# Expert answers written in token order from inside the expert phase, in a two-layer attention and mixture-of-experts kernel

## Chip, cores and metric

One core of a Trainium2 chip runs the whole program. The metric is the device time of one execution in microseconds, the median of several runs. The profile is of one further execution of the same program.

## What is computed

The input is 8 batches of 256 tokens with 128 channels. Each of two layers normalizes the tokens and adds to them a causal attention with 16 heads and a mixture of experts. Layer 0 routes with a capacity per expert; layer 1 sends every token to its two best of 8 experts (128 to 512 to 128 with GELU and biases) and adds their answers, weighted by a softmax over the two. The part that the change touches, cut from the reference:

```python
logits = xn @ router_w.T + router_b
top_w, top_idx = jax.lax.top_k(logits, TOP_K)
top_w = jax.nn.softmax(top_w.astype(jnp.float32), axis=-1)
out = jnp.zeros_like(x)
for e in range(NUM_EXPERTS):
    gate = jnp.sum(jnp.where(top_idx == e, top_w, 0.0), axis=-1)
    h = jax.nn.gelu(x @ up_w[e].T + up_b[e], approximate=False)
    h = h @ down_w[e].T + down_b[e]
    out = out + gate[:, None] * h
```

Here `x` is the normalized token of layer 1, which attention reads too.

## The kernel before, in words

All five engines run their own program in raw semaphore style. A plan written out in `attention_plan` (a list of items, each with a step t = 0 to 18 and a unit u = 0 to 11 inside it) sets the order of the work on every engine alike. A step works on four batches at once: projections (`qk`, `val`) of batch t, the row maxima of the scores (`nat` on TensorE, `max` on DVE, L1062) of batch t-1, transposed scores and exponentials (`st` L1516, `exp` on ACT L827) of t-2, and the product with the values (`pv`, L1538) and the output projection of t-3. The maxima of a half of the heads go through DRAM (`mrow`, SP's queue, L584 and L588) and the queries and keys too (`stack`, L557 to L577, loaded for the next step). Steps 0 to 7 begin the batches of layer 0, steps 8 to 15 those of layer 1. POOL adds the two halves of the rotary embedding (L734).

Layer 1's experts run in one phase, `moe`, behind step 14. In step 12 the slot of each of the 4096 (token, choice) rows in a list sorted by expert is worked out; the list is cut into 39 tiles of 128 rows, each of one expert. From there on:

- POOL scatters the normalized tokens into the list `xs` in DRAM, by 32 indirect DMAs (`scatter`, L745, two per plan item `scat`): 8 in step 12, 12 in step 13, 12 in step 14. Between them stand the rotations.
- In `moe`, TensorE first adds the experts' down biases: it transposes the gates (16 transposes, L1659), ACT copies them (L908), 16 small matmuls weight the bias rows (L1714), and DVE adds the results to X (L1307).
- SP loads `xs` in groups of four tiles (L614) and stores the answers `ysl` in list order (L620).
- For each tile, TensorE transposes the rows (`turn`, L1674), multiplies by the up weights (`up`, L1684) and the down weights (`down`, L1694). DVE copies the tile's weights out of EW by an expert number in a register (E_W1 L1287, E_W2 L1295), the up bias (L1290), the transposed rows out of PSUM (E_XT, L1292), and the answer out of PSUM (`evict`, L1303). ACT does the GELU (L919).
- Behind the phase, in step 15 and the start of step 16, POOL gathers the answers into token order by 32 indirect DMAs (`gather`, L754, plan items `back`), and DVE adds them to X with their weights (`add_experts`, L1329, plan items `yc`, at steps 15 to 18).

## Time and profile before

| | us |
|---|---|
| median of 3 runs | 565.89 |
| lowest and highest | 562.05, 566.07 |
| the profiled execution | 570.7 |
| its span in the trace | 568.8 |
| TensorE busy in it | 465.9 (82%) |
| DVE busy | 321.6 (57%) |
| ACT busy | 249.2 (44%) |
| POOL busy | 173.5 (31%) |

The profiled execution has a time of its own, 1.9 us more than its span. All positions (such as 474.8) are us from the start of that span. A busy time is a share of the whole span, so what one stretch is worth has to be read from that stretch. "remote" as the releaser of a wait means that the trace doesn't show who ended it, "issue" that the engine waited for nothing that the trace shows.

Steps 13 and 14 are the stretches 323.4 to 354.8 and 354.8 to 386.4; `moe` runs from 386.4 to 474.8, and its first tile's up matmuls start at 395.37. Step 15 is 474.8 to 529.3, step 16 529.3 to 545.3, and steps 17 and 18 end the span.

### The profile page before, as it was taken

The numbers are of one execution on the slowest core, as the hardware profiler recorded it, in microseconds if no ns is written. First come the engines' busy times: TensorE is split into PE (matmuls) and PEld (weight loads), VectorE is DVE, ScalarE is ACT, GpSimd is POOL, SyncE is SP. The second block draws the span as 40 slices with busy tenths as digits, with TensorE's granted clock in tenths as the row PEclk, the third lists the DMA queues.
The fourth block names the chain that finished last, engine by engine and source line by source line (L and its number), as shares of the span: only waits on it lengthen the run. The fifth ranks groups of instructions, "written<-read, shape, count | busy, mean of one in ns | idle before, by whom it ended". The sixth has DMA issues, their size and how long they took to land.

```text
span 568.8 us, 10264 instructions
## 1 busy us (share of the span) xinstructions
PE 465.9 (82%) x3503; PEld 346.7 (61%) x3503; DVE 321.6 (57%) x974; ACT 249.2 (44%) x564; POOL 173.5 (31%) x226
## 2 busy tenths in 40 slices
PE   2768899889999999899897976758999998424985
PEld 1645667577778687686565443426999996211542
DVE  5366621165688788688689543524566664211852
ACT  1811555445555554464454233313655554101552
POOL 5720200022544354354442471620000003773000
PEclk9999999989999999999999886957999999765997
DMA  5641313812332231023471130220121211421020
GB/s 149 174 107 42 106 48 111 252 62 63 112 99 78 59 116 55 21 76 120 124 203 54 60 100 30 80 88 1 57 75 58 57 52 43 127 53 32 4 62 18
DMA packets 51441, 45.89 MB, mean 81 GB/s; under 512 B 4968, under 2 KB 46464, under 8 KB 51392
## 3 DMA queue, kind: packets, MB, share of 16 engines
q1 hardware_dynamic: 47424, 35.54, 22.0%
q10 hardware_dynamic: 1728, 5.20, 3.0%
q0 software_dynamic: 2240, 4.53, 3.0%
q8 instruction: 27, 0.44, 0.3%
q14 instruction: 22, 0.18, 0.1%
HBM read 26.24 MB, written 19.01 MB: 80 GB/s over the span
## 4 chain that ended last, share of the span: by engine, by line
PE 45%; issue 26%; DVE 10%; another core or an unknown queue 5%; POOL 4%; ACT 4%; DMA 4%; SPq 1%; ACTq 0%; DVEq 0%; POOLq 0%
PE ps_P L1538 6%; PE ps_S L1516 6%; PE ps_N L1487 6%; PE ps_N L1483 4%; PE ps_M L1735 3%; DVE NM L1062 2%; PE ps_M L1581 2%; PE ps_M L1618 2%; POOL xs L745 2%; PE ps_P L1572 2%; DMA X<-in_L_attn_x 2%; PE ps_N L1728 2%; PE ps_S L1728 2%; DVE ROT L1091 1%
## 5 line engine op out<-in xcount | busy, mean ns | idle before, releaser
L1062 DVE TENSOR_REDUCE NM<-ps_N 128x2 f32<-128x512 f32 (+1 forms) x192 | 128.3, 682 | 93.1 <-remote 44.8
L827 ACT ACTIVATE PT<-ps_S 128x512 f32<-128x512 f32 x192 | 112.6, 593 | 144.2 <-PE ps_S L1516 82.0
L1487 PE MATMUL ps_N<-STK 96*128 96x256 f32 (+1 forms) x256 | 106.0, 458 | 0.0
L1516 PE MATMUL ps_S<-STK 100*128 100x128 f32 (+5 forms) x352 | 94.5, 344 | 4.4 <-ACT PT L827 3.2
L692 POOL TENSOR_SCALAR_AFFINE_SELECT PT<-PT 128x512 f32<-128x512 f32 x80 | 49.1, 637 | 145.1 <-ACT PT L827 145.1
L1483 PE MATMUL ps_N<-maskb,identb 128*128 128x256 bf16 (+1 forms) x192 | 63.7, 332 | 11.4 <-issue 9.0
L1516 PEld LDWEIGHTS ps_S<-STK 104*128 104x128 f32 (+1 forms) x352 | 62.4, 199 | 8.8 <-ACT PT L827 4.5
L1538 PE MATMUL ps_P<-PT,VA 128*32 128x256 f32 (+1 forms) x1024 | 62.5, 351 | 4.5 <-issue 4.0
L1487 PEld LDWEIGHTS ps_N<-STK 96*128 96x128 f32 x256 | 53.6, 210 | 5.0 <-issue 0.7
L734 POOL TENSOR_TENSOR ROT<-ROT 128x256 f32<-128x256 f32 (+1 forms) x16 | 11.3, 727 | 132.3 <-DVE ROT L1091 132.3
L1538 PEld LDWEIGHTS ps_P<-PT,VA 128*32 128x32 f32 x1024 | 28.6, 114 | 35.5 <-issue 22.1
L919 ACT ACTIVATE LATE<-ps_N,ucol 128x128 f32<-128x128 f32 x104 | 29.7, 370 | 19.0 <-PE ps_N L1684 19.0
L1483 PEld LDWEIGHTS ps_N<-maskb,identb 128*128 128x128 bf16 x192 | 20.3, 106 | 29.0 <-issue 19.6
L745 POOL DMA_INDIRECT xs<-XN,slot x32 | 31.0, 970 | 18.6 <-DVE slot L1252 9.5
L1513 PE MATMUL ps_S<-identb,maskb 128*128 128x256 bf16 (+1 forms) x72 | 25.1, 348 | 13.1 <-ACT PT L827 8.8
L1684 PE MATMUL ps_N<-LATE 128*128 128x128 f32 x208 | 30.0, 290 | 0.6 <-DVE LATE L1292 0.6
L1572 PE MATMUL ps_P<-WP,ONT 128*128 128x128 f32 x64 | 12.8, 330 | 20.4 <-issue 10.8
L1684 PEld LDWEIGHTS ps_N<-LATE 128*128 128x128 f32 x208 | 26.9, 202 | 1.6 <-DVE LATE L1287 0.9
L1572 PEld LDWEIGHTS ps_P<-WP,ONT 128*128 128x128 f32 x64 | 10.2, 223 | 23.9 <-issue 23.8
L1295 DVE COPY LATE<-EW 128x512 f32 x39 | 16.6, 427 | 13.7 <-PE ps_P L1694 7.3
L1341 DVE TENSOR_SCALAR LATE<-ps_M,consts 128x320 f32 x8 | 4.4, 551 | 33.1 <-PE ps_M L1735 33.1
L1114 DVE TENSOR_TENSOR MS<-ps_M,MS 8x256 fp32r<-8x256 f32 x32 | 13.1, 408 | 17.3 <-ACT MS L834 11.5
(197 smaller groups left out, 824.8 us busy)
## 6 DMA issues: line engine op xcount, KB each, us to landing
STK<-scr SPq DMA_DIRECT2D x96, 96.0 KB
scr<-XQ SPq DMA_DIRECT2D x24, 256.0 KB
ROT<-in_L_ffn_W SPq DMA_DIRECT2D x16, 256.0 KB, 3.1
EW<-in_moe ACTq DMA_DIRECT2D x8, 512.0 KB, 3.4
scr<-XQ SPq DMA_DIRECT2D x24, 128.0 KB
xs<-zero SPq DMA_DIRECT2D x1, 2496.0 KB, 11.0
LATE<-xs SPq DMA_DIRECT2D x9, 256.0 KB, 2.8
ysl<-LATE SPq DMA_DIRECT2D x9, 256.0 KB, 2.3
```

The source lines that it names most:

```text
L692: last = pool.affine_select(out=v, in_=v, compare_op=ALU.is_ge, fill=0.0, base=0, pattern=[[0, 4], [1, P]], channel_multiplier=-1)
L745: pool.indirect_dma_start(xs, bass.IndirectOffsetOnAxis(ap=slot[:, i, k:k + 1], axis=0), XN[:, i, :], None)\
L827: act.activation(PT[:, g, r, :], bank[s][:], ACT.Exp, scale=SCALE).then_inc(exp_ok, 1)
L919: act.activation(E_H[j % 2][:, P * m:P * (m + 1)], bank[UP_BANKS[j % 3]][:, P * m:P * (m + 1)], ACT.Gelu, bias=ucol[j % 2][:, m:m + 1]).th ...
L1062: dve.tensor_reduce(NM[b % 2][:, h, qt, :].rearrange("q (p c) -> q c p", p=2)[:, slots[0]:slots[-1] + 1, :], bank[s][:].rearrange("q (c p ...
L1483: mm(diag, identb[:], maskb[:, None, :].broadcast_to((P, many, P)), start=True, stop=False, skip_group_check=True)
L1487: last = mm(s[:, 2 * w_ * i:2 * w_ * (i + 1)], stk[0:QK_ROWS, c, P * qt:P * (qt + 1)], stk[0:QK_ROWS, k_slots(L, c, 2 * h, 2), 0:w_], star ...
L1513: mm(s[:].rearrange("k (h q) -> k h q", h=len(slots))[:, :, 0:P], maskb[:], identb[:, None, :].broadcast_to((P, len(slots), P)), start=Tru ...
L1516: last = mm(s[:, n * i:n * (i + m)], stk[rows, k_slots(L, c, g, 1), P * kt:P * (kt + 1)], stk[rows, c:c + m, T - n:T], start=not masked, s ...
L1538: last = mm(o, va[:, kt, head, :], pr, start=(kt == 0), stop=(kt == 1))
L1572: last = mm(bank["P1"][:, P * q:P * (q + 1)], ONT[:, P * q:P * (q + 1)], Wo[L], start=True, stop=True)
L1684: last = mm(o[:, P * m:P * (m + 1)], E_W1[j % 2][:, P * m:P * (m + 1)], E_XT[j % 2], start=True, stop=True)
```

## The change

The answers are written to DRAM in token order by the phase itself, tile by tile, and the down bias is added where the answer leaves PSUM.

- Each row of `xs` gets a 129th column that holds the row's place in the token-ordered list (1 + 2 x token + choice). The normalized tokens live in a buffer XI of 129 columns; its last column is filled from a table among the constants, and rewritten by POOL (L758 of the new file) between the first choice's 16 scatters and the second's. The plan has one scatter a unit: 7 in step 12, 9 and 3 with the rewriting between them in step 13, 13 in step 14.
- `places` on DVE turns the column of four tiles into row numbers EI; padding rows, whose column is zero, get places of their own behind the tokens.
- `evict` becomes an addition of the PSUM tile and a slice of the table B2 (down biases, broadcast to all partitions in the prologue by one DMA of 983 KB on POOL's queue), into a ring of four E_Y buffers. POOL scatters each buffer to `yt` as soon as it is filled (39 indirect DMAs, L768).
- SP's group stores go; behind the last scatter it loads the answers by four DMAs of 512 KB (`answers`, L630), ahead of the next items of the plan, `mrow(1,5,1)` and `stack(1,7)`.
- The gate transposes, the bias matmuls, their ACT copies, the additions to X, the operations that made the gates' table, and the 32 gathers go. An ACT operation at the head of the phase (`early`) uses the GELU table before the first tile needs it. The additions `yc` stand earlier in the plan.

The diff, cut to its core:

```diff
-YC_AT = (46, 48, 52, 54, 59, 62, 77, 81)
+YC_AT = (43, 45, 47, 49, 53, 56, 60, 64)
...
             if t == NB + 4 and u == 7:
                 plan.append(("homes",))
-            if t == NB + 4 and u in (10, 11):
-                plan.append(("gate1" + "ab"[u - 10],))
+            if t == NB + 4 and u == 10:
+                plan.append(("gate1",))
             at = 12 * (t - NB - 4) + u
-            if 5 <= at < 5 + 2 * NT - 2 and at % 2 == 1:
-                plan.append(("scat", (at - 5) // 2))
-            if at == 34:
-                plan.append(("scat", NT - 1))
-            if 37 <= at < 37 + NT:
-                plan.append(("back", at - 37))
+            if 5 <= at < 35:
+                plan.append(("scat", at - 5))
+            if at in (33, 34):
+                plan.append(("scat", at - 3))
             if at in YC_AT:
...
-        xs, ysl = dram("xs", (NROW, C)), dram("ysl", (NROW, C))
+        xs, yt = dram("xs", (NROW, C + 1)), dram("yt", (1 + 2 * NT * P + NROW, C))
...
-            def store_group(g):
-                n = min(GRP, NTILE - GRP * g)
-                sp.wait_ge(ey_ok, GRP * g + n)
-                sp.dma_start(ysl[P * GRP * g:P * (GRP * g + n)].rearrange("(j p) c -> p j c", p=P),
-                             E_Y[g % 2][:, 0:n, :]).then_inc(ys_w[g % 2], 16)
+            def answers(tc):
+                sp.dma_start(Y[:, 4 * tc:4 * tc + 4].rearrange("p i k c -> p i (k c)"),
+                             yt[1:1 + 2 * NT * P].rearrange("(i p k) c -> p i (k c)", p=P, k=2)[:, 4 * tc:4 * tc + 4])\
+                  .then_inc(back_in[tc], 16)
 
             def moe():
                 sp.wait_ge(scat_w, 16 * 2 * NT)
-                for g in range(2):
+                for g in range(NGRP):
                     load_group(g)
-                for g in range(NGRP):
-                    if g + 2 < NGRP:
-                        load_group(g + 2)
-                    store_group(g)
+                for i in range(4):
+                    sp.wait_ge(yt_w[i], 16 * ((NTILE - i + 3) // 4))
+                for tc in range(4):
+                    answers(tc)
...
+            pool.dma_start(B2[:].rearrange("p a c -> p (a c)"), b2_d.broadcast_to((P, NSTK * (KS + 16) * (C // 4)))).then_inc(f_in, 16)
...
-            def scatter(i):
-
-                if i == 0:
+            def scatter(m):
+
+                k, i = divmod(m, NT)
+                if m == 0:
                     pool.wait_ge(slot_ok, 1)
                     pool.wait_ge(xs_zero, 16)
                     pool.wait_ge(xnb_ok, NT)
-                for k in range(2):
-                    pool.indirect_dma_start(xs, bass.IndirectOffsetOnAxis(ap=slot[:, i, k:k + 1], axis=0), XN[:, i, :], None)\
-                        .then_inc(scat_w, 16)
-
-            def gather(i):
-
-                if i == 0:
-                    for g in range(2):
-                        pool.wait_ge(ys_w[g], 16 * ((NGRP + 1 - g) // 2))
-                for k, y in enumerate((XN, Y1)):
-                    pool.indirect_dma_start(y[:, i, :], None, ysl, bass.IndirectOffsetOnAxis(ap=slot[:, i, k:k + 1], axis=0))\
-                        .then_inc(back_in[i // 4], 16)
+                if m == NT:
+                    pool.wait_ge(scat_w, 16 * NT)
+                    pool.tensor_scalar(XI[:, :, C], K[:, CO_TOK:CO_TOK + NT], 1.0, 1.0, ALU.add, ALU.mult).then_inc(tok_ok, 1)
+                    pool.wait_ge(tok_ok, 1)
+                pool.indirect_dma_start(xs, bass.IndirectOffsetOnAxis(ap=slot[:, i, k:k + 1], axis=0), XI[:, i, :], None)\
+                    .then_inc(scat_w, 16)
+
+            def moe():
+
+                for j in range(NTILE):
+                    pool.wait_ge(ei_ok, j // GRP + 1)
+                    pool.wait_ge(ey_ok, j + 1)
+                    pool.indirect_dma_start(yt, bass.IndirectOffsetOnAxis(ap=EI[:, j // GRP % 3, j % GRP:j % GRP + 1], axis=0),
+                                            E_Y[j % 4], None).then_inc(yt_w[j % 4], 16)
...
-            def gate_rows():
-
-                for g in range(4):
-                    act.wait_ge(gT_full, g + 1)
-                    if g >= 2:
-                        act.wait_ge(b2_full, g - 1)
-                    act.activation(gT[g % 2], bank[f"N{g % 2}"][0:E1, :], ACT.Copy).then_inc(gT_ok, 1)
-
             def moe():
 
-                gate_rows()
+                act.activation(early[:], K[:, 0:1], ACT.Gelu)
...
-                def evict(j):
-
-                    g = j // GRP
+                def places(g):
+
+                    dve.wait_ge(xs_in[g % 2], 16 * (g // 2 + 1))
+                    n = min(GRP, NTILE - GRP * g)
+                    link(dve.scalar_tensor_tensor(out=aside[:, 0:n], in0=E_X[g % 2][:, 0:n, C], scalar=0.0,
+                                                  in1=K[:, CO_DUMP + GRP * g:CO_DUMP + GRP * g + n], op0=ALU.is_equal, op1=ALU.mult))
+                    dve.tensor_tensor(EI[:, g % 3, 0:n], aside[:, 0:n], E_X[g % 2][:, 0:n, C], ALU.add).then_inc(ei_ok, 1)
+
+                def evict(j, at):
+
                     dve.wait_ge(ey_full, j + 1)
-                    if g >= 2:
-                        dve.wait_ge(ys_w[g % 2], 16 * (g // 2))
-                    dve.tensor_copy(E_Y[g % 2][:, j % GRP, :], bank[DOWN_BANKS[j % 2]][:, 0:C]).then_inc(ey_ok, 1)
-
-                for g in range(4):
-                    dve.wait_ge(b2_full, g + 1)
-                    last = dve.tensor_tensor(X[:, 4 * g:4 * g + 4, :], bank[f"S{g % 2}"][:].rearrange("q (t c) -> q t c", t=4),
-                                             X[:, 4 * g:4 * g + 4, :], ALU.add)
-                    last.then_inc(b2_ok, 1)
+                    if j >= 4:
+                        dve.wait_ge(yt_w[j % 4], 16 * (j // 4))
+                    dve.tensor_tensor(E_Y[j % 4].rearrange("p (a c) -> p a c", a=4),
+                                      bank[DOWN_BANKS[j % 2]][:, 0:C].rearrange("p (a c) -> p a c", a=4),
+                                      B2[:, bass.ds(at, 4), :], ALU.add).then_inc(ey_ok, 1)
+
+                ats = []
                 for j in range(NTILE):
-                    at = dve.value_load(home[0:1, j:j + 1], min_val=expert_home(0), max_val=expert_home(E1 - 1))
-                    weights(j, at)
+                    ats.append(dve.value_load(home[0:1, j:j + 1], min_val=expert_home(0), max_val=expert_home(E1 - 1)))
+                    if j % GRP == 0:
+                        places(j // GRP)
+                    weights(j, ats[j])
                     if j >= 2:
-                        evict(j - 2)
+                        evict(j - 2, ats[j - 2])
                 for j in range(NTILE - 2, NTILE):
-                    evict(j)
-                dve.wait_ge(b2_ok, 4)
+                    evict(j, ats[j])
                 dve.wait_ge(ey_ok, NTILE)
                 dve.sem_inc(moe_ok, 1)
 
             def add_experts(b):
 
-                dve.wait_ge(back_in[b // 2], 16 * 8)
+                dve.wait_ge(back_in[b // 2], 16)
...
-                pe.wait_ge(g1_ok, 1)
-                for g in range(4):
-                    if g >= 2:
-                        pe.wait_ge(gT_ok, g - 1)
-                    for j in range(4):
-                        last = pe.transpose(bank[f"N{g % 2}"][0:E1, P * j:P * (j + 1)], gate[:, 4 * g + j, :], ident)
-                    last.then_inc(gT_full, 1)
-                    if g == 0:
-                        continue
-                    down_bias(g - 1)
-                down_bias(3)
-
                 def turn(j):
 
                     if j % GRP == 0:
                         pe.wait_ge(xs_in[j // GRP % 2], 16 * (j // GRP // 2 + 1))
                     if j >= 2:
                         pe.wait_ge(et_ok, j - 1)
-                    elif j == 1:
-                        pe.wait_ge(b2_ok, 4)
-                    pe.transpose(bank[TURN_BANKS[j % 2]][:, 0:P], E_X[j // GRP % 2][:, j % GRP, :], ident).then_inc(et_full, 1)
+                    pe.transpose(bank[TURN_BANKS[j % 2]][:, 0:P], E_X[j // GRP % 2][:, j % GRP, 0:C], ident).then_inc(et_full, 1)```

In POOL's program around the phase, before (ROT are the rotations of steps 13 to 15, xs the list, ysl the answers in list order; the last two rows repeat 16 times):

```order
L745 DMA xs<-XN,slot 4992x128 x12
L734 TENSOR_TENSOR ROT<-ROT 128x256
L734 TENSOR_TENSOR ROT<-ROT 32x256
L754 DMA XN<-ysl,slot 128x128
L754 DMA LATE<-ysl,slot 128x128
```

and in the changed kernel, from step 13 on:

```order
L760 DMA xs<-XI,slot 4992x129 x9
L758 TENSOR_SCALAR XI<-consts 128x16
L760 DMA xs<-XI,slot 4992x129 x3
L745 TENSOR_TENSOR ROT<-ROT 128x256
L745 TENSOR_TENSOR ROT<-ROT 32x256
L760 DMA xs<-XI,slot 4992x129 x13
L768 DMA yt<-LATE,EI 9089x128 x39
```

The 32 gathers behind the last rotation are gone; 39 scatters of answers stand behind the last scatter of tokens, ahead of that rotation.

In TensorE's program at the head of the phase, before (consts is the identity, LATE the buffer that holds the phase's tiles):

```order
L1659 MATMUL ps_N<-consts,gate 8x128 x8
L1714 MATMUL ps_S<-d2row,LATE 128x128 x4
L1659 MATMUL ps_N<-consts,gate 8x128 x4
L1714 MATMUL ps_S<-d2row,LATE 128x128 x8
L1674 MATMUL ps_M<-consts,LATE 128x128
L1674 MATMUL ps_S<-consts,LATE 128x128
L1684 MATMUL ps_N<-LATE 128x128 x4
```

and in the changed kernel:

```order
L1541 MATMUL ps_P<-PT,VA 32x128 x4
L1663 MATMUL ps_M<-consts,LATE 128x128
L1663 MATMUL ps_S<-consts,LATE 128x128
L1673 MATMUL ps_N<-LATE 128x128 x4
L1683 MATMUL ps_P<-LATE 128x128 x4
```

The turns of the first two tiles follow the last product with the values of step 14 directly.

In DVE's program, a tile in the loop that begins a group of four, before (ISA are register operations):

```order
L1287 COPY LATE<-EW 128x512
L1290 COPY ucol<-consts 128x4
L1292 COPY LATE<-ps_M 128x128
L1295 ISA
L1295 COPY LATE<-EW 128x512
L1303 COPY LATE<-ps_P 128x128
```

and in the changed kernel:

```order
L1300 SCALAR_TENSOR_TENSOR aside<-LATE,consts 128x4
L1302 TENSOR_TENSOR EI<-aside,LATE 128x4
L1286 ISA
L1286 COPY LATE<-EW 128x512
L1289 ISA
L1289 COPY ucol<-consts 128x4
L1291 COPY LATE<-ps_M 128x128
L1294 ISA
L1294 COPY LATE<-EW 128x512
L1309 ISA
L1309 TENSOR_TENSOR LATE<-ps_P,B 128x128
```

Two small operations stand ahead of the weight copy, in every fourth tile, and the copy that ended the tile is an addition with a register operation ahead of it.

## Rows read from the trace of the kernel before

**Rows 1.** Windows by stage: us; PE, PEld, DVE, ACT, POOL busy; PEclk, DMA share, GB/s.

```profile
386.40:395.40 9.00, 7.68 (x51) 5.73 (x51) 3.64 (x8) 2.24 (x4) 0.00 (x0) 0.83 0.01 2
395.40:474.80 79.40, 78.27 (x661) 76.18 (x661) 50.86 (x192) 45.89 (x157) 0.00 (x0) 0.98 0.20 57
474.80:529.30 54.50, 27.03 (x146) 14.02 (x146) 13.66 (x30) 10.70 (x20) 31.76 (x34) 0.69 0.23 62
529.30:545.30 16.00, 15.24 (x140) 9.72 (x136) 13.46 (x33) 8.82 (x17) 0.00 (x0) 1.00 0.02 5
```

**Rows 2.** Waits in step 15 (474.8 to 529.3): us in total, times, longest.

```profile
DVE NM L1062 <- remote: 30.9, 5, 12.6
ACT PT L827 <- remote: 30.0, 4, 11.5
```

**Rows 3.** Timeline in step 15: start us, us, engine line op, [idle before <-releaser].

```profile
502.11 0.78 PE L1487 MATMUL ps_N<-STK 96*128 96x512 f32 x1
...
511.18 0.69 DVE L1062 TENSOR_REDUCE NM<-ps_N 128x4 f32<-128x512 f32 x1 [6.11 <-remote]
```

**Rows 4.** Line L754 on POOL: duration ns min/median/max, first and last start.

```profile
L754 POOL DMA_INDIRECT XN<-ysl,slot x16: 943/947/1008, 479.5 to 517.1; - x16
L754 POOL DMA_INDIRECT LATE<-ysl,slot x16: 942/947/961, 480.8 to 518.4; - x16
```

**Rows 5.** Line L745 on POOL, steps 12 to 14.

```profile
L745 POOL DMA_INDIRECT xs<-XN,slot x32: 957/962/1123, 312.0 to 373.5; - x32
```

**Rows 6.** Timeline in step 14, behind the last burst of scatters.

```profile
376.61 0.60 ACT L827 ACTIVATE PT<-ps_S 128x512 f32<-128x512 f32 x1 [7.25 <-remote]
```

**Rows 7.** Line L1303 (evict) on DVE, even tiles: the first and the last.

```profile
L1303 DVE COPY LATE<-ps_P x20: 282/284/291, 401.1 to 474.4; 128x128 f32<-128x128 f32 x20
```

**Rows 8.** Timeline of a tile in the middle of the loop.

```profile
443.58 0.28 DVE L1292 COPY LATE<-ps_M 128x128 f32<-128x128 f32 x1
...
443.97 1.13 PE L1684 MATMUL ps_N<-LATE 128*128 128x128 f32 x8
...
444.49 0.28 DVE L1303 COPY LATE<-ps_P 128x128 f32<-128x128 f32 x1
...
445.01 0.43 DVE L1287 COPY LATE<-EW 128x512 f32 x1 [0.24 <-issue]
```

**Rows 9.** Timeline at the start of step 15.

```profile
474.85 1.10 PE L1446 MATMUL ps_M<-XT,WP 128*128 128x256 f32 x4 [0.47 <-DVEq L1319]
...
482.12 0.39 PE L1513 MATMUL ps_S<-identb,maskb 128*128 128x512 bf16 x1 [2.00 <-ACT PT L827]
```

**Rows 10.** DMA issues of the page: KB each, us to landing.

```profile
EW<-in_moe ACTq DMA_DIRECT2D x8, 512.0 KB, 3.4
xs<-zero SPq DMA_DIRECT2D x1, 2496.0 KB, 11.0
```

**Rows 11.** Timeline of SP's queue in step 15, the store of mrow.

```profile
483.27 0.29 SPq L584 DMA_DIRECT2D scm<-MS  x1
```

**Rows 12.** Timeline of the head of the phase.

```profile
395.37 2.05 PE L1684 MATMUL ps_N<-LATE 128*128 128x128 f32 x8 [0.65 <-DVE LATE L1292]
...
397.50 1.28 ACT L919 ACT_TABLE_LOAD   x1 [5.85 <-PE ps_N L1684]
```

**Rows 13.** Timeline of the tail.

```profile
565.52 0.62 DVE L1329 SCALAR_TENSOR_TENSOR X<-LATE,tif,X 128x128 f32<-128x128 f32 x2
```

**Rows 14.** Groups of DVE in the tile loop: busy us, mean ns, idle before.

```profile
L1287 DVE COPY LATE<-EW 128x512 f32 x38 | 16.2, 427 | 10.5 <-PE ps_N L1684 4.9 <-issue 4.3 <-PE ps_S L1684 1.1
L1290 DVE COPY ucol<-consts 128x4 f32 x38 | 6.2, 164 | 2.5 <-ACT LATE L919 2.5
```

**Rows 15.** Timeline in step 14, the first scatter of the burst.

```profile
359.49 0.98 POOL L745 DMA_INDIRECT xs<-XN,slot  x1 [0.16 <-issue]
...
360.18 0.75 DVE L1078 TENSOR_TENSOR XQ<-ROT,XQ 128x256 fp32r<-128x256 f32 x2 [1.75 <-ACT XQ L818]
```

**Rows 16.** Line L1078 on DVE over the whole span.

```profile
L1078 DVE TENSOR_TENSOR XQ<-ROT,XQ x16: 404/414/427, 218.3 to 480.5; 128x256 fp32r<-128x256 f32 x8, 32x256 fp32r<-32x256 f32 x8
```

More of the change, by code:

```diff
@@ L57 @@
 CO_LN = CO_RW + E1
-CO_UB = CO_LN + 2
+CO_TOK = CO_LN + 2
+CO_DUMP = CO_TOK + NT
+CO_UB = CO_DUMP + NTILE
 NCONST = CO_UB + 2 * (KS + 16) + KS + 4 + 4 + HC
@@ L116, in expert_home, with down_biases @@
     return (e // 3) * (KS + 16) + KS + 4 + 4 * (e % 3)
+def down_biases(w):
+    t = np.zeros((1, NSTK * (KS + 16), C // 4), np.float32)
+    for e in range(E1):
+        t[0, expert_home(e):expert_home(e) + 4] = w["L1_ffn_down_b"][e].reshape(4, C // 4)
+    return t.reshape(1, -1)
 PE_MASK = 10
 FFN_AFTER, MOE_AFTER = 2, 14
-YC_AT = (46, 48, 52, 54, 59, 62, 77, 81)
+YC_AT = (43, 45, 47, 49, 53, 56, 60, 64)
 def attention_plan():
@@ L301, with build @@
 DIRECT = ["L0_attn_x", "L0_attn_bv", "L0_attn_bo", "L0_ffn_W1", "L0_ffn_W2", "L1_attn_bv", "L1_attn_bo",
-          "L1_ffn_router_b", "L1_ffn_down_b"]
-def build(nc, w, table, wp_d, moe_d, out):
+          "L1_ffn_router_b"]
+def build(nc, w, table, wp_d, moe_d, b2_d, out):
     ctx = ExitStack()
@@ L449, in build @@
         scat_w = sem("scat_w")
-        xs_in, ys_w = ([sem(f"{n}{i}") for i in range(2)] for n in ("xs_in", "ys_w"))
+        tok_ok, ei_ok = sem("tok_ok"), sem("ei_ok")
+        xs_in, yt_w = [sem(f"xs_in{i}") for i in range(2)], [sem(f"yt_w{i}") for i in range(4)]
         back_in = [sem(f"back_in{i}") for i in range(4)]
@@ L763, in _ @@
                     scatter(item[1])
-                if item[0] == "back":
-                    gather(item[1])
+                if item[0] == "moe":
+                    moe()
                 if item[0] == "po":
@@ L1268, in gates_a @@
                 link(dve.tensor_tensor(tif[:], top[:, :, 2:4], rz[:, :, None].broadcast_to((P, NT, 2)), ALU.mult))
-            def gates_b():
-                dve.wait_ge(slot_ok, 1)
-                for k in range(2):
-                    last = dve.tensor_tensor((sel if k == 0 else ex)[:], oh[:, :, k, :], bc(tif[:, :, k:k + 1]), ALU.mult)
-                link(last)
-                dve.tensor_tensor(gate[:], sel[:], ex[:], ALU.add).then_inc(g1_ok, 1)
             def moe():
@@ L1326, in add_experts @@
                     dve.wait_ge(yc_ok, b)
-                for k, y in enumerate((XN, Y1)):
+                for k in range(2):
                     for i in (2 * b, 2 * b + 1):
-                        last = dve.scalar_tensor_tensor(out=X[:, i, :], in0=y[:, i, :], scalar=tif[:, i, k:k + 1], in1=X[:, i, :],
+                        last = dve.scalar_tensor_tensor(out=X[:, i, :], in0=Y[:, i, k, :], scalar=tif[:, i, k:k + 1], in1=X[:, i, :],
                                                         op0=ALU.mult, op1=ALU.add)
@@ L1706, in moe @@
                     down(j)
-            def down_bias(g):
-                pe.wait_ge(gT_ok, g + 1)
-                if g >= 2:
-                    pe.wait_ge(b2_ok, g - 1)
-                for j in range(4):
-                    last = mm(bank[f"S{g % 2}"][:, P * j:P * (j + 1)], gT[g % 2][:, P * j:P * (j + 1)], d2row[:],
-                              start=True, stop=True)
-                last.then_inc(b2_full, 1)
             def ffn():
@@ L1786 @@
     arrays["in_table"] = constants(full)
+    arrays["in_b2"] = down_biases(full)
     arrays["in_w0"], arrays["in_w1"] = (np.ascontiguousarray(x) for x in layer_weights(full))
-    table, moe_d, *wp_d = (nc.dram_tensor(n, arrays[n].shape, F32, kind="ExternalInput").ap()
-                           for n in ("in_table", "in_moe", "in_w0", "in_w1"))
+    table, moe_d, b2_d, *wp_d = (nc.dram_tensor(n, arrays[n].shape, F32, kind="ExternalInput").ap()
+                           for n in ("in_table", "in_moe", "in_b2", "in_w0", "in_w1"))
     out = nc.dram_tensor("out_0", (NB, T, C), F32, kind="ExternalOutput").ap()
-    build(nc, aps, table, wp_d, moe_d, out)
+    build(nc, aps, table, wp_d, moe_d, b2_d, out)
     r = run_bass_kernel_spmd(nc, [arrays], core_ids=[0])
```

37 lines of the change are left out of this document (19 added, 18 removed).

## The prediction

> **What bounds the kernel now.** I read the table by stage first [rows 1]. TensorE (PE) is the engine that most stages wait for: it works 78.27 of 79.40 us in the loop over the 39 expert tiles, and 15.24 of 16.0 in step 16. Two stages stand out. The stretch ahead of the tiles (386.4 to 395.4) is 9.0 us long, and step 15, right behind the tiles, is 54.5 us long with 27.03 us of PE work in it and POOL busy for 31.76.
>
> For step 15 the waits came next [rows 2]: DVE's maximum over scores stood 30.9 us for a releaser that the trace can't name, and ACT's exponential 30.0 us. The order of time shows what that is [rows 3]: PE's matmul L1487 starts at 502.11 and takes 0.78 us, and DVE's reduction of its bank starts at 511.18 after 6.11 us of waiting. The data were there some 8 us earlier; the news of it was not. What runs at that time is POOL: 32 indirect gathers of 0.95 us, 16 into each of two buffers by turns, the first at 479.5 and the last at 518.4, so one every 38.9/31 = 1.25 us [rows 4]. The same sign stands in step 14 behind a burst of twelve indirect scatters that ends at 374.4: ACT's exponential at 376.61 has waited 7.25 us for "remote" [rows 5, 6]. So I read step 15 as this: while POOL issues indirect DMAs back to back, PE's completions reach the other engines late. Step 16, whose kind of work is the same but without them, takes 16.0 us.
>
> In the tile loop PE is full, but DVE stands close behind it. A tile takes 1.93 us (the first eviction starts at 401.1, the 39th at 474.4: 73.3/38) [rows 7]. In a tile of the middle [rows 8], evict L1303 at 444.49, then E_W1 of the next tile (L1287) at 445.01 and so on round; E_XT (L1292) of one tile ends at 443.86 and the first matmul that needs it starts at 443.97. DVE has little to give in that chain.
>
> **The change part by part.** All sums are against the profiled execution, 570.7 us (span 568.8 and 1.9 around it). The median of the runs is 565.89, so I multiply by 565.89/570.7 = 0.9916 at the end.
>
> *Gathers leave step 15.* What remains is a step like 16 with its 16.0 us [rows 1], plus what step 15 has and step 16 lacks: projections for the last batch (about 2.5 us: PE's L1446 takes 1.10 us, L1449 is like it, and smaller ones follow) and the reload of the exponential's table with the wait for POOL's rotation (PE stood 2.00 us for the exponential at 482.12) [rows 9]. That makes 20.5. New in it are the four answer loads, 2 MB in all, on SP's queue ahead of mrow(1,5,1) and stack(1,7). By 512 KB in 3.4 us they take 13.6 us one after the other; by 2496 KB in 11.0 they take 9.0 [rows 10]. SP can send them about 3 us into the step, when the last scatter has landed, so they are done at +12 to +16. The mrow store goes out at 483.27, 8.5 us into the step before [rows 11], and its pieces would then share the rings with the answers; the heads that need it come in the second half of the step, near +12. I take 3 us of delay (0 to 5). Step 15: 20.5 + 3 - 54.5 = -31.0.
>
> *Head of the expert phase.* The 16 gate transposes, 16 bias matmuls and their ACT copies go. Up(0) starts at 395.37 now, 9.0 us behind the end of step 14 [rows 1, 12]. Without it there remain the turn of tile 0 (its rows were loaded during step 14), E_W1, the small copy and E_XT, about 0.9 us behind the end of step 14, so up(0) at about 387.4: -7.9. What is late next is DVE's weight copy, and that is in the 0.9. The GELU table (1.28 us at 397.50) is loaded ahead of the first tile instead of behind up(0); as PE has up(1) to do meanwhile, I give it -0.4 (0 to -1.3).
>
> *Scatters.* Still 32, but 7, 9+3 and 13 a burst instead of 8, 12 and 12, with a stop in the middle one, where POOL waits for the first 16 and rewrites the place column. Long bursts are what hurts: in step 15 (54.5 - 20.5)/32 = 1.06 us a DMA. The split takes about three DMAs out of the hurtful part of one burst (-3.2); the one more in step 14 and the one less in step 12 cancel about. I take -2.5 (-5 to +3).
>
> *Smaller ones.* The additions of expert answers move from steps 15 to 18 to steps 15 to 17; the last of them (four operations of L1329 on DVE, 0.62 us for two) stands in the tail just ahead of the output's store [rows 13]. -1.5: -1.0 there, -0.5 in step 16. The constants get 55 columns more, +0.2 (0 to +0.5). The 983 KB bias table comes in on POOL's queue where layer 1's weights wait anyway: nothing; if that cover were gone, by the rows on 512 KB it is 6.5 us.
>
> Sum so far: -31.0 - 7.9 - 0.4 - 2.5 - 1.5 + 0.2 = -43.1.
>
> *The tile loop pays.* First, `places` puts two 4-element DVE operations ahead of every fourth tile; the nearest row is the 4-element copy L1290, 164 ns [rows 14]: 10 x 2 x 0.164 = +3.3, in full, as DVE's chain has no slack. Second, the eviction becomes an addition with a slice taken by register: 39 x 0.03 = +1.2 (0 to 39 x 0.24 = 9.4, the issue gap ahead of E_W1 [rows 8]). Third, POOL now works beside DVE in every tile. It has time (1.25 of 1.93 us), and the E_Y ring of four gives a scatter some 7 us to land, so the new wait in the eviction isn't reached. If it were, the next tile's E_W1 copy would stand behind it on DVE, and PE behind that. What the two engines do to each other the trace shows for one operation: DVE's L1078 at 360.18, beside the scatter of 359.49, takes no longer than elsewhere (0.75 for two, median 0.414 each) [rows 15, 16]. DVE's weight copies (427 ns each [rows 14]) never ran beside an indirect DMA in this trace. Bounds: none at all, or both copies of a tile held for a whole DMA each: 0.95 - 0.23 of slack for the first and 0.95 for the second, 1.7 us a tile, 66 us. L1078 is the nearest row, so I stay near the lower end: POOL and the two copies exclude each other and POOL gives way, 1.25 + 2 x 0.427 = 2.10 us a tile against 1.93, +0.17 x 39 = +6.6. Loop: 3.3 + 1.2 + 6.6 = +11.1.
>
> The Trainium skill ("SBUF — State Buffer", Who interferes with whom) speaks against this part: SBUF-to-SBUF copies of DVE in a two-port mode and GpSimd hold one shared port pair in turn, and whoever issues first keeps it for the whole instruction, while tensor_tensor contends only with GpSimd's reads. L1078 agrees with the second half; no run here shows the first. By that rule the evicted tile's scatter, issued just ahead of E_W1, would hold that copy, which is the first rival below.
>
> Net: -43.1 + 11.1 = -32.0; 570.7 - 32.0 = 538.7, times 0.9916 = 534.2. I say **534**.
>
> **The rivals.**
> *One copy held.* The scatter starts when the eviction ends (444.77), E_W1 at 445.01 [rows 8]. If E_W1 waits until the DMA instruction is over, it loses 0.95 - 0.24 = 0.71, less some 0.16 of slack in E_XT: 0.55 a tile, +21.5 in place of +6.6. Time: (538.7 + 14.9) x 0.9916 = 549. For: DVE's order puts that copy right behind. Against: L1078 is not held, and POOL may start behind E_W1.
> *Every indirect DMA hurts wherever it is issued.* At 1.06 us each, 39 x 1.06 = 41.4 in place of 6.6: 573.5, or 569. For: it is the same instruction. Against: behind the twelve scatters from 359.49 on, ACT's late exponential starts at 376.61 [rows 6, 15], so the chip works off 17.1/12 = 1.43 us a DMA; a backlog arises at one per 1.25 us, and one per 1.93 us stays ahead of it.
> *Slower: both copies held.* 1.7 us a tile, +66 in place of 6.6: 598, or 593. The break-even is (43.1 - 4.5)/39 = 0.99 us a tile; from 1.14 on it is slower by over 1%. For: DVE's copies are 0.85 us of each tile, POOL's issue 0.95. Against: it needs two collisions with one DMA of 0.95 us per tile.
> *Step 15 doesn't get shorter.* If the late news is not the gathers' doing, or the 2 MB in front of mrow and stack hold the step as long, -31.0 goes: 569.7, or 565. Against: the gathers' span and the stall's agree, and stack has the rest of the step to land.
>
> **How the numbers follow.** Forecast 0.62, one copy held 0.18, every DMA hurts 0.07, both held 0.06, no shorter step 0.07. The range: low end with nothing paid in the loop, no delay by the answers (-3.0), the scatters at -5 (-2.5) and the table at -1.3 (-0.9): 570.7 - 43.1 - 6.4 = 521.2, times 0.9916 = 517, and I go to 515; upper end behind the one held copy with the slice at its upper bound, 549 + 8 = 557. 515 to 557 leaves the last three out, 0.2. About 1% (5.7 us) is what a measurement of this kernel can tell from no change. Faster by more: the forecast, most of the first rival and a part of the others, 0.82; within 1%: 0.11; slower: 0.07.
>
> **What would show it.** Right: step 15 near 23 us with no long "remote" wait; up(0) within 1 us of step 14's end; the tile loop near 90 us, with L1287 still at 427 ns. Wrong: DVE's weight copies growing towards 1 us (first or third rival; the loop at 100 or 145 us); "remote" waits inside the loop (second); step 15 standing on STK or scm, or on the same waits without gathers (fourth).

## The result and the profile after

The changed kernel takes 525.05 us (median of 10 runs, 521.62 to 529.13), the kernel before 565.98 in the same comparison: ratio 0.927, 95% interval 0.9237 to 0.9303. That is 41 us less; the forecast was 534, 32 us less, with 515 to 557 as its range. Runs marked as one run below have no interval.

The profiled execution of the changed kernel took 523.77 us (span 522.0), 46.9 less than the profiled one of before. Its windows by stage, with the columns of [rows 1], for steps 12, 13, 14, the expert phase, step 15, and the rest:

```profile
295.67:320.27 24.60, 19.62 (x169) 12.06 (x165) 18.46 (x54) 8.24 (x18) 9.51 (x11) 0.97 0.21 64
320.27:348.94 28.67, 22.09 (x147) 13.03 (x146) 13.85 (x31) 10.15 (x22) 13.21 (x15) 0.79 0.22 65
348.94:378.13 29.19, 19.76 (x150) 12.02 (x146) 12.43 (x28) 9.26 (x20) 13.92 (x15) 0.82 0.28 84
378.13:459.82 81.69, 78.59 (x663) 74.68 (x664) 56.71 (x214) 46.03 (x159) 36.93 (x38) 1.00 0.20 57
459.82:481.77 21.95, 17.78 (x147) 11.14 (x148) 14.23 (x35) 10.36 (x20) 3.01 (x4) 1.00 0.46 150
481.77:522.00 40.23, 31.25 (x272) 18.21 (x268) 19.64 (x54) 17.70 (x36) 0.00 (x0) 0.94 0.11 30
```

Against [rows 1]: step 15 is 21.95 us long instead of 54.5. The matmuls are the same (147 in the trace, 146 before), but TensorE is busy with them for 17.78 us instead of 27.03, at a granted clock of 1.00 instead of 0.69. In the kernel before, TensorE stood still for up to 6.8 us at a time from 486.4 on, and from 492 to 504 its granted clock reads 0.50, the lower of its two levels (1.2 instead of 2.4 GHz): a matmul of L1487 that took 0.48 us at 484.55 took 0.78 at 502.11. So of the 32.5 us that step 15 lost, some 9 (27.03 - 17.78, an estimate) are TensorE working slower, in the wake of the waits. Head and tile loop, 9.0 and 79.4 us, are 81.69 together. The two longest waits of step 15 in the changed kernel, and the longest of TensorE for a DMA:

```profile
ACT PT L841 <- PE ps_S L1519: 7.0, 7, 2.7
ACT XQ L831 <- POOL ROT L745: 5.7, 1, 5.7
...
PE ps_S L1516 <- DMA STK<-scm: 2.1, 1, 2.1
```

No "remote" is left: 60.9 us of it stood in [rows 2]. ACT's wait for the rotation on POOL is not new (5.6 us before). What is new is TensorE's 2.1 us for STK<-scm, behind the answers' loads. The head of the phase, beside [rows 12]:

```profile
378.15 1.28 ACT L918 ACT_TABLE_LOAD   x1
...
378.60 0.30 PE L1663 MATMUL ps_M<-consts,LATE 128*128 128x128 f32 x1 [0.48 <-ACT PT L841]
...
379.37 0.79 PE L1673 MATMUL ps_N<-LATE 128*128 128x128 f32 x5 [0.37 <-DVE LATE L1291]
```

The first turn follows step 14 directly, and up(0) starts 1.24 us behind its end (378.13) instead of 9.0. In the loop, the evictions, POOL's scatters and the weight copies of E_W1 (L1286) and E_W2 (L1294): duration min/median/max, first and last start:

```profile
L1309 DVE TENSOR_TENSOR LATE<-ps_P,B x20: 271/283/292, 383.4 to 459.4; 128x128 f32<-128x128 f32 x20
...
L768 POOL DMA_INDIRECT yt<-LATE,EI x39: 955/957/1200, 384.4 to 460.8; - x39
...
L1286 DVE COPY LATE<-EW x39: 426/427/429, 378.2 to 455.5; 128x512 f32 x39
...
L1294 DVE COPY LATE<-EW x39: 416/428/672, 379.1 to 456.4; 128x512 f32 x39
```

A tile takes (459.4 - 383.4)/38 = 2.00 us, against 1.93 [rows 7]. E_W1 keeps its 427 ns in every tile; E_W2 has a maximum of 672.

So the 46.9 us of the two profiled executions lie here: step 15 -32.5, head -7.7, scatters' steps 12 to 14 -6.0 (25.4, 31.4 and 31.6 us before), the tile loop from up(0) to step 15 +1.0, steps 16 to the end +0.7, and what lies ahead of step 12 -2.4. The last is not the change's doing, as far as the runs show (last section).

### The profile page after: what moved, and what is told of

It is laid out like the page before. It is cut to its first block, busy times and chain, and to the rows that moved or that the text cites. A ratio compares the mean times of both kernels' runs of the same rounds, so it can differ in the third digit from the quotient of the medians.

```text
span 522.0 us, 10260 instructions
## 1 busy us (share of the span) xinstructions
PE 445.9 (85%) x3455; PEld 333.5 (64%) x3455; DVE 323.1 (62%) x988; ACT 246.2 (47%) x561; POOL 181.6 (35%) x234
## 4 chain that ended last, share of the span: by engine, by line
PE 64%; DVE 10%; issue 8%; DMA 6%; ACT 5%; POOL 2%; SPq 2%; another core or an unknown queue 2%; ACTq 0%; POOLq 0%; DVEq 0%
PE ps_S L1519 7%; PE ps_P L1541 6%; PE ps_N L1490 6%; PE ps_N L1673 5%; PE ps_N L1486 4%; PE ps_M L1714 3%; PE ps_P L1683 3%; PE ps_M L1683 3%; DMA scm<-MS 3%; PE ps_M L1584 2%; PE ps_M L1621 2%; PE ps_S L1673 2%; DVE NM L1069 2%; PE ps_P L1575 2%; PE ps_P L1558 2%
## 5 line engine op out<-in xcount | busy, mean ns | idle before, releaser
L841 ACT ACTIVATE PT<-ps_S 128x512 f32<-128x512 f32 x192 | 112.5, 592 | 112.4 <-PE ps_S L1519 86.4
L1490 PE MATMUL ps_N<-STK 96*128 96x256 f32 (+1 forms) x256 | 102.8, 444 | 0.0
L1519 PE MATMUL ps_S<-STK 100*128 100x128 f32 (+5 forms) x352 | 92.4, 338 | 3.7 <-ACT PT L841 3.2
L1519 PEld LDWEIGHTS ps_S<-STK 104*128 104x128 f32 (+1 forms) x352 | 61.9, 198 | 8.2 <-ACT PT L841 4.4
L1486 PE MATMUL ps_N<-maskb,identb 128*128 128x256 bf16 (+1 forms) x192 | 62.1, 323 | 4.5 <-DVE NM L1069 4.1
L1541 PE MATMUL ps_P<-PT,VA 128*32 128x256 f32 (+1 forms) x1024 | 57.7, 342 | 0.5 <-ACT PT L841 0.4
L768 POOL DMA_INDIRECT yt<-LATE,EI x39 | 38.5, 988 | 53.4 <-DVE LATE L1309 42.7
L1490 PEld LDWEIGHTS ps_N<-STK 96*128 96x128 f32 x256 | 51.8, 202 | 4.7 <-issue 0.7
L1541 PEld LDWEIGHTS ps_P<-PT,VA 128*32 128x32 f32 x1024 | 27.5, 112 | 28.0 <-issue 13.8
L925 ACT ACTIVATE LATE<-ps_N,ucol 128x128 f32<-128x128 f32 x104 | 29.7, 368 | 23.2 <-PE ps_N L1673 20.6
L760 POOL DMA_INDIRECT xs<-XI,slot x32 | 31.0, 968 | 18.6 <-DVE slot L1259 9.5
L1516 PE MATMUL ps_S<-identb,maskb 128*128 128x256 bf16 (+1 forms) x72 | 23.8, 331 | 8.4 <-ACT PT L841 4.0
L1673 PE MATMUL ps_N<-LATE 128*128 128x128 f32 x208 | 28.6, 280 | 1.8 <-issue 0.8
L1673 PEld LDWEIGHTS ps_N<-LATE 128*128 128x128 f32 x208 | 25.2, 191 | 4.5 <-DVE LATE L1286 2.0
L1294 DVE COPY LATE<-EW 128x512 f32 x39 | 18.9, 485 | 11.7 <-PE ps_M L1683 7.7
L1346 DVE TENSOR_SCALAR LATE<-ps_M,consts 128x320 f32 x8 | 4.4, 551 | 33.1 <-PE ps_M L1714 33.1
L1286 DVE COPY LATE<-EW 128x512 f32 x39 | 16.7, 427 | 8.3 <-issue 3.7
## 6 DMA issues: line engine op xcount, KB each, us to landing
EW<-in_moe ACTq DMA_DIRECT2D x8, 512.0 KB, 3.3
LATE<-yt SPq DMA_DIRECT2D x4, 512.0 KB, 5.7
```

Source lines behind the costliest of these rows:

```text
L760: pool.indirect_dma_start(xs, bass.IndirectOffsetOnAxis(ap=slot[:, i, k:k + 1], axis=0), XI[:, i, :], None)\
L768: pool.indirect_dma_start(yt, bass.IndirectOffsetOnAxis(ap=EI[:, j // GRP % 3, j % GRP:j % GRP + 1], axis=0), E_Y[j % 4], None).then_inc(y ...
L841: act.activation(PT[:, g, r, :], bank[s][:], ACT.Exp, scale=SCALE).then_inc(exp_ok, 1)
L925: act.activation(E_H[j % 2][:, P * m:P * (m + 1)], bank[UP_BANKS[j % 3]][:, P * m:P * (m + 1)], ACT.Gelu, bias=ucol[j % 2][:, m:m + 1]).th ...
L1486: mm(diag, identb[:], maskb[:, None, :].broadcast_to((P, many, P)), start=True, stop=False, skip_group_check=True)
L1490: last = mm(s[:, 2 * w_ * i:2 * w_ * (i + 1)], stk[0:QK_ROWS, c, P * qt:P * (qt + 1)], stk[0:QK_ROWS, k_slots(L, c, 2 * h, 2), 0:w_], star ...
```

## The experiments

**Does the gathers' absence shorten step 15?** The kernel before without them:

```diff
-                for k, y in enumerate((XN, Y1)):
-                    pool.indirect_dma_start(y[:, i, :], None, ysl, ...)
...
-                dve.wait_ge(back_in[b // 2], 16 * 8)
```

> The kernel before without its 32 gathers and without the wait for them: the experts' answers are left out (the additions take what lies in the buffers). If the gathers make step 15 long (theory A), it falls from 54.5 to 20 to 22 us and the total from 566 to 531 to 535. Rival (the step is long for the table reload, the rotation, SP's loads or a cold TensorE): above 35 us.

Measured: 535.65 us (one run). The window of step 15:

```profile
473.63:494.99 21.36, 19.29 (x147) 12.31 (x147) 13.09 (x30) 10.37 (x20) 1.42 (x2) 0.92 0.20 60
```

33.1 us less than [rows 1]. The gathers did it, all of it; the rival that step 15 stays long is out. The total came 0.65 us above what was expected.

**Is it the gathers or their pace?** The kernel before with every gather in its place and a POOL memset of 420 columns between two of them:

```diff
+                    if n > 0:
+                        pool.memset(idle[:], 0.0).then_inc(idle_ok, 1)
                     pool.indirect_dma_start(y[:, i, :], None, ysl, ...)
```

> The kernel before, with all of its gathers where they were, and a POOL memset of 420 columns between any two of them: one per 1.6 us instead of 1.25 (same result). If it is the pace that hurts (theory A), not where the gathers stand, step 15 loses its remote waits and falls from 54.5 to 21 to 30 us, though the gathers now last 51 us instead of 40; the additions then wait for them in steps 16 and 17 (DVE L1329). Total 535 to 550. Rival B (each gather holds PE's completions up for 1 us wherever it stands): 32 us of delay as before, total 563 to 572.

Measured: 538.29 us, ratio 0.9493 (0.9458 to 0.9528). Step 15's window, the gathers by source, and DVE's wait for them in steps 16 to 18:

```profile
470.92:492.31 21.39, 19.33 (x146) 12.48 (x146) 12.27 (x27) 9.92 (x20) 16.54 (x23) 0.92 0.31 90
...
L760 POOL DMA_INDIRECT XN<-ysl,slot x16: 950/950/1093, 475.6 to 523.0; - x16
...
DVE X L1335 <- DMA LATE<-ysl,slot: 4.7, 2, 2.6
```

Now the 32 gathers run beside the attention for 50 us (start to start 1.58) and step 15 is 21.39 us long. Slowing POOL down took 28.5 us off the kernel: the gathers as such were harmless, their pace was not. So about 28 of the change's 41 us could be had by that memset alone.

**The pace in the tile loop.** The changed kernel with its 39 scatters in bursts of ten, behind a ring of 14 buffers:

```diff
-                    pool.wait_ge(ey_ok, j + 1)
+                    if j % 10 == 0:
+                        pool.wait_ge(ey_ok, min(j + 10, NTILE))
```

> The changed kernel with the answers' scatters in bursts: POOL waits until ten tiles are evicted and then issues their ten scatters back to back (a ring of 14 buffers, and place numbers kept for all groups; the result is the same). Theory A: from the fifth or sixth DMA of a burst on PE's completions come late, and DVE and ACT in the tile loop stand for 'remote' releasers several us at each of the three full bursts; the loop, 81.0 us in the changed kernel, takes 90 to 105. Rival B: the DMAs are the same 39, so nothing changes, 80 to 83. Rival D (the phase's matmuls or waits aren't touched by this at all, only attention's are): 80 to 83 too.

Measured: 569.49 us (one run), the whole gain of the change gone. The first burst on POOL (first and last scatter), a late start on ACT inside it and one on DVE behind it, and the evictions by source:

```profile
405.81 0.96 POOL L768 DMA_INDIRECT yt<-LATE,EI  x1 [33.68 <-DVE LATE L1309]
...
417.21 0.96 POOL L768 DMA_INDIRECT yt<-LATE,EI  x1 [0.30 <-issue]
```

```profile
415.99 1.14 ACT L925 ACTIVATE LATE<-ps_N,ucol 128x128 f32<-128x128 f32 x4 [6.73 <-remote]
...
420.30 0.43 DVE L1294 COPY LATE<-EW 128x512 f32 x1 [8.41 <-remote]
...
L1309 DVE TENSOR_TENSOR LATE<-ps_P,B x20: 278/283/292, 387.4 to 495.0; 128x128 f32<-128x128 f32 x20
```

A tile takes (495.0 - 387.4)/38 = 2.83 us on the mean, which is 31.6 us more in the loop than in the changed kernel: 1.05 for each of the 30 scatters issued inside it, close to the 1.06 of the gathers in the prediction. Some 9 of them are again TensorE's clock: it is busy for 87.41 us in the loop, at 0.86, and for 78.59 in the changed kernel, at 1.00. The loop takes 112.1 us, more than the 90 to 105 expected. From the third tile behind a burst on it runs at its usual pace again.

Step 15 takes 31.75 us instead of 21.95, but for another reason. The last nine scatters stand in POOL's program ahead of the rotation that ACT needs for the step:

```profile
505.70 0.96 POOL L768 DMA_INDIRECT yt<-LATE,EI  x1 [0.31 <-issue]
506.68 1.40 POOL L745 TENSOR_TENSOR ROT<-ROT 128x256 f32<-128x256 f32 x2
508.18 0.42 ACT L831 ACTIVATE XQ<-ROT 128x256 fp32r<-128x256 f32 x1 [13.82 <-issue]
...
510.87 0.61 PE L1516 MATMUL ps_S<-identb,maskb 128*128 128x512 bf16 x1 [10.11 <-ACT PT L841]
```

The scatters end at 506.66, the rotations run until 508.08, and ACT, which waits 5.7 us at this place in the changed kernel, has waited 13.8. No wait in that step is "remote".

The same in bursts of four:

> As the run with bursts of ten scatters in the tile loop, but in bursts of four (a ring of eight buffers): the mean pace is one per 2.00 us again, inside a burst one per 1.25. With bursts of ten a tile took 2.83 us on the mean. If what counts is a backlog that grows at one per 1.25 us and is worked off in the pause (theory A), four are too few: 2.00 to 2.05 us a tile, no remote waits, total 520 to 528. If any back-to-back pair holds PE's completions up, a tile takes 2.5 to 2.8 us and the total is 545 to 565.

Measured: 532.76 us (one run), 2.29 a tile ((465.9 - 379.0)/38), no remote waits in the loop. Both expectations missed: from one burst's start to the next, 404.42 to 413.89, the four tiles take 9.47 us instead of 8.0, and one of them 3.6. The timeline of that burst shows where:

```profile
404.42 0.96 POOL L768 DMA_INDIRECT yt<-LATE,EI  x1 [4.68 <-DVE LATE L1309]
...
408.24 0.96 POOL L768 DMA_INDIRECT yt<-LATE,EI  x1 [0.30 <-issue]
408.81 0.62 DVE L1294 COPY LATE<-EW 128x512 f32 x1 [1.64 <-PE ps_M L1683]
```

ACT's next GELU starts late too, at 410.28, 1 us behind the burst. The copy at 408.81 waited for a down product that ended at about 407.3, between the third start (406.98) and the fourth, so it is at the third or fourth DMA that lateness begins. "Any pair hurts" is out as well (2.5 to 2.8 us a tile). No run has bursts of three in the loop, but the three scatters of step 13 that stand by themselves in the changed kernel (340.03 to 342.57) leave no remote wait behind them.

**The pace of the scatters of tokens** (steps 12 to 14). The changed kernel with a memset of 160, 290, 420 or 768 columns ahead of each scatter, or with at most two under way:

```diff
+                    pool.memset(idle[:], 0.0).then_inc(idle_ok, 1)
                 pool.indirect_dma_start(xs, ..., XI[:, i, :], None)
```

> The changed kernel with one more rule: a scatter of tokens waits until the one before the previous has landed, so at most two are under way, and POOL starts one about every 1.7 us instead of 1.25 (a scatter lands some 3.2 us after its start). In the changed kernel steps 12, 13 and 14 take 24.6, 28.7 and 29.2 us, and DVE and ACT wait 34 us in them for 'remote' releasers. Theory A (PE's completions come late while POOL issues indirect DMAs faster than something works them off, about one per 1.43 us): at 1.7 us nothing piles up; the remote waits fall below 8 us, steps 12 and 13 come to 22 to 24 us each; step 14 gains less, as its last scatter now ends about 22 us into it and the list is read after that. Total 514 to 520. Rival B (each indirect DMA holds PE's completions up for about 1 us wherever it stands): remote waits stay near 34 us and the steps at 24 to 30; total 524 to 530.

> The changed kernel with a POOL memset of 768 columns (about 0.7 us) ahead of each scatter of tokens, so that one starts about every 2.0 us, the pace of the tile loop; no wait for a landing. Theory A: no remote waits over 1 us in steps 12 to 14. Rival B: about 34 us of them in all, as in the changed kernel. A third theory C (it is the count of DMAs under way that matters, not the pace) can't be told from A here; the next run does that. The last scatter of step 14 ends some 26 us into it, so step 14 is no shorter than 29 and the total stays within 518 to 530.

> The same with a memset of 160 columns (0.15 to 0.3 us), so that a scatter starts about every 1.5 us. The number under way is then 3.2/1.5 = 2.1 against 2.6 in the changed kernel, the pace just slower than one per 1.43 us. Theory A with that drain: remote waits in steps 12 to 14 fall from 34 us to below 10. If the drain is slower than 1.5, or if a gap of POOL as such is needed, they stay above 20.

> The changed kernel with a POOL memset of 420 columns ahead of each scatter of tokens, one start per 1.6 us. With 160 columns (1.39 us) 30 us of remote waits were left, with 768 (1.88 us) none. Theory A with a drain of 1.43 us a DMA: none over 1 us, steps 12 and 13 near 23 and 19 us, the last scatter some 21 us into step 14, total 511 to 517. If the limit lies between 1.6 and 1.88: 10 to 30 us of remote waits and 517 to 524.

> The changed kernel with a POOL memset of 290 columns ahead of each scatter of tokens, one start per 1.5 us. At 1.39 us 30 us of remote waits were left and the last scatter ended at 364.4; at 1.6 us none were left, but the last scatter ended at 369.3 and the phase's first turn waited for the list (373.6). If the limit is at 1.43 us (theory A's drain), 1.5 has no remote waits over 1 us and the phase starts 1 to 3 us earlier than at 1.6: median 513 to 517. If the limit is between 1.5 and 1.6: remote waits of 10 to 30 us, 516 to 521.

Measured, from the windows and waits of each profiled execution (remote: waits of ACT and DVE in steps 12 to 14; step 14: its start to the phase's first turn; list: what TensorE's wait for the loaded list takes of that):

| | one per us | remote us | step 12 | step 13 | step 14 | list | time us |
|---|---|---|---|---|---|---|---|
| changed kernel | 1.26 | 36.4 | 24.6 | 28.7 | 29.7 | none | 525.05 |
| at most two | 1.26 in pairs | 11.5 | 23.3 | 21.8 | 32.2 | 8.0 | 520.27, ratio 0.919 (0.9137 to 0.9242) |
| 160 columns | 1.39 | 30.5 | 24.2 | 22.3 | 27.7 | none | 517.53, one run |
| 290 | 1.49 | 16.4 | 23.2 | 19.6 | 29.2 | 7.7 | 518.07, ratio 0.9147 (0.9117 to 0.9177) |
| 420 | 1.60 | none | 23.2 | 18.4 | 33.3 | 9.4 | 521.9, one run |
| 768 | 1.88 | none | 23.2 | 18.6 | 40.3 | 12.7 | 527.41, one run |

The waits shrink with the pace and are gone between 1.49 and 1.60 us, later than the 1.43 that I had expected. From 290 columns on, and with at most two under way, the other side shows: the last scatter comes so late that the phase has to wait for the list. With 420 columns:

```profile
370.63 0.94 SPq L627 DMA_DIRECT2D LATE<-xs  x2
...
373.61 0.45 PE L1668 MATMUL ps_M<-consts,LATE 128*128 128x128 f32 x1 [9.36 <-DMA LATE<-xs]
```

The run with 290 columns beats the changed kernel: its interval ends at 0.9177, the changed kernel's begins at 0.9237. The single run with 160 columns can't be told from it. The 524 to 530 us of rival B for the run with two under way did not come; nor did theory A's remote waits below 8 us. Whether the pace itself counts or the number of DMAs under way stays open: a scatter lands 3 us or more after its start (in the run with at most two, the one of 326.82 let that of 329.87 go), so in the other runs the two change together.

**What the scatters cost the loop.** The changed kernel without them and with the last loads reading rows of the list:

```diff
-                    pool.indirect_dma_start(yt, ..., E_Y[j % 4], None).then_inc(yt_w[j % 4], 16)
```

> The changed kernel without the 39 scatters of answers; the four loads at the end read rows of the list instead, so the experts' answers are left out. It tells what the scatters cost the tile loop where they stand one per tile. In the changed kernel up(0) to step 15 takes 80.5 us against 79.5 before; some E_W2 copies (L1294) take 0.67 us instead of 0.427, 2.3 us in all. If these lie on the path, the loop falls by 2 to 3 us and the total to 519 to 522; if they are hidden, the loop stays within 1 us and only the wait for the last landing (1 to 2 us) may go.

Measured: 516.05 us (one run). Evictions by source, and E_W2:

```profile
L1304 DVE TENSOR_TENSOR LATE<-ps_P,B x20: 283/283/290, 381.1 to 455.5; 128x128 f32<-128x128 f32 x20
...
L1291 DVE COPY LATE<-EW x39: 416/427/429, 376.8 to 452.6; 128x512 f32 x39
```

1.96 us a tile and no copy over 429 ns. So the scatters cost 0.04 us a tile, 1.6 in all, less than the 2 to 3 expected; the other 0.03 of the 0.07, 1.1 us, is `places` and the new eviction. The total fell by 9.0 us, though, below the 519 to 522 expected. Of the 7.7 between the two spans 3.9 lie behind the loop, where the answers' loads go out at 455.85, as step 15 begins (455.98), and not 3.3 us into it (463.13, step 15 at 459.82); another 1.0 lies ahead of step 12, which the edit does not touch.

**The answers' loads on SP's queue.** Three of the four moved behind mrow(1,5,1):

```diff
+            late_at = plan.index(("mrow", 1, 5, 1)) + 1
+            attention(plan[to:late_at])
+            for tc in range(1, 4):
+                answers(tc)
```

> The changed kernel with three of the four answer loads moved behind mrow(1,5,1) on SP's queue; the first stays ahead, as the first additions need it. In the changed kernel the mrow store is issued at 468.23 and its load back at 471.93, 3.7 us later (1.5 in the kernel before), and TensorE stands 2.11 us for STK<-scm. If the 2 MB ahead of it are the cause, that gap falls to 1.5 to 2 us and TensorE's wait is gone: step 15 1.5 to 2.2 us shorter, total 522.5 to 524 (changed kernel 525.05). Rival: the wait comes from the exponentials or the late start of the step anyway, or DVE now stands for the later answers: 525 or more.

Measured: 530.21 us, ratio 0.9392 (0.9321 to 0.9464), slower than the changed kernel. Step 15's wait for STK<-scm is gone, and a longer one stands at the start of step 16:

```profile
PE ps_N L1489 <- DMA STK<-scr: 6.0, 1, 6.0
```

stack(1,7) had the 1.5 MB in front of it instead. Then behind both, with the pace of 290 columns and later additions:

```diff
-YC_AT = (43, 45, 47, 49, 53, 56, 60, 64)
+YC_AT = (43, 45, 53, 55, 57, 60, 62, 64)
```

> The pace of 1.5 us and the answers' loads in another order: the first ahead of mrow(1,5,1), the other three behind mrow and stack(1,7), with the additions that need them six to ten units later. Three loads between mrow and stack took TensorE's 2.11 us wait for STK<-scm away, but made it wait 5.99 us for STK<-scr. Behind both, neither wait should be left, and DVE adds the answers in steps 16 and 17: 1.5 to 2.5 us below the run with the pace alone, median 511 to 515. Rival: the answers then come late for DVE, or the last additions lengthen the tail: no gain over the pace alone.

Measured: 520.78 us, ratio 0.9192 (0.9167 to 0.9218), 2.7 above the pace alone, where 511 to 515 was expected. Step 15 is 21.4 us now (22.5 with the pace alone), but the next store of maxima, step 16's first, stands behind the three loads: issued at 471.82, loaded back at 477.60, and TensorE waits for it.

```profile
471.82 0.40 SPq L597 DMA_DIRECT2D scm<-MS  x1
477.60 0.56 SPq L601 DMA_DIRECT2D STK<-scm  x2
...
479.57 0.37 PE L1524 MATMUL ps_S<-identb,maskb 128*128 128x256 bf16 x1 [4.88 <-DMA STK<-scm]
```

Steps 16 to 18 take 45.5 us against 40.5. Ahead of these items, as the change has it, was the best place tried.

## Why the prediction was right and where it was not

The cause of the gain was right, and most of the sum's error lies in one term, the tile loop. Against the profiled execution, for which the sum was made, it gave 538.7 and 523.77 were measured, 14.9 too much. That the forecast is only 9 above the median is luck: the factor 0.9916 took off 4.5, for a profiled execution slower than the median, and the changed kernel's was faster than its median (523.77 against 525.05). The 14.9, measured less forecast: tile loop -8.4, scatters -3.5, ahead of step 12 -2.4, gathers -1.5, first tile -1.3, head +0.2, smaller ones +2.0.

- *Gathers.* The step was right in cause and size: -31.0 forecast, -32.5 in the profile, with the answers' delay at 2.1 us for the 3 that I took. The prediction held the second rival to be unlikely because a slower pace should not hurt; the paced gathers showed that it does not.
- *Every DMA hurts wherever it is issued.* Out as worded; at one per 2 us the scatters cost 0.04 us. But its price held for a case that the rival did not name: in bursts of ten the scatters inside the loop cost 1.05 us each. My figure for what is worked off, 1.43 us a DMA, was too low: at 1.49 there are still 16 us of remote waits. The loop's 2.0 us cleared the limit by less than the prediction's margin.
- *Tile loop.* The term that was mis-sized. Forecast +11.1 (places 3.3, slice 1.2, POOL beside DVE 6.6); measured 0.07 x 39 = 2.7 in the tiles, and the loop takes 80.5 us from up(0), not the "near 90" that was to show the forecast right. DVE's chain has more slack than "in full" assumed: `places` takes its 0.33 us in every fourth tile and costs, with the slice, 1.1 in all. And the step that failed is that POOL and the two copies exclude each other: they hardly get in each other's way. The changed kernel's timeline has an E_W2 copy that starts under a scatter and one that lies under it from start to end:

```profile
406.76 0.96 POOL L768 DMA_INDIRECT yt<-LATE,EI  x1 [1.42 <-DVE LATE L1309]
...
410.71 1.07 POOL L768 DMA_INDIRECT yt<-LATE,EI  x1 [0.84 <-DVE EI L1302]
```

```profile
407.27 0.67 DVE L1294 COPY LATE<-EW 128x512 f32 x1 [0.23 <-PE ps_P L1683]
...
411.23 0.43 DVE L1294 COPY LATE<-EW 128x512 f32 x1
```

  The first takes 0.24 us more than its 0.43, the second nothing more, but there the scatter takes 1.07 instead of its 0.957: something of the two does collide, now on one side, now on the other. Of the 34 E_W2 copies that overlap a scatter, 9 take 0.63 to 0.67 us; the 16 that lie wholly under one all keep to 0.43; the mean over all 39 is 485 ns. Both rivals with held copies (0.55 and 1.7 us a tile) are out. The scatter starts some 0.75 us behind the eviction's end (407.87 and 0.27 for one, then 408.89), so it meets mostly E_W2 and not, as I had placed it, E_W1 from its start. The Trainium skill ("SBUF — State Buffer", Who interferes with whom) has a DVE copy in a two-port mode and a GpSimd instruction take turns at the shared ports, and whoever issues first keep them for the whole instruction. Here the scatters at 406.76 and 410.71 issued first and did not keep the copies out for their 0.96 and 1.07 us. Whether these copies run in such a mode the trace does not show; what they cost beside a scatter, the measurement decides.
- *Head.* -7.9 forecast, -7.7 measured. For the table load ahead of the first tile I gave 0.4: from up(0) to the first eviction 5.7 us passed before (395.37 to 401.06), 4.0 now, -1.7, beyond the bound of 1.3. But not all of that need be the table: up(0) itself took 2.05 us before and takes 1.13 now, as the granted clock in the head was 0.83 and is 1.00 in the phase. The sum had no term for the clock, and no run separates the two.
- *Scatters.* -2.5 forecast, -6.0 in the profile, beyond the -5 to +3 of the prediction. The pause in the middle of step 13 gives its burst a rest, as I said; why step 14 with one scatter more got 2.4 us shorter I did not separate.
- *Smaller ones.* -1.5 for the additions did not come: steps 16 to the end are 0.7 longer. Where the tail's 1.0 us went, no run separates.

## What to carry to other kernels

Where an engine waits for a releaser that the trace can't name, look at what POOL does in that stretch: indirect DMAs issued back to back made TensorE's completions late by up to 12 us at a time, and spacing them to one per 1.6 us removed that at once, without moving anything. In this kernel a long burst cost about 1 us for each DMA, whichever way the data went (33.1 on 32 gathers, 31.6 on 30 scatters), TensorE's lower clock included; a burst of four cost 1.5 in all. And when queue items trade places, price both neighbours: what was moved out of the way of one load stood in front of the next.
